# Self-attention scores in windows of 16 tokens, with the probabilities spread by DMA

**Profile.** How to read it: one execution, slowest core, us unless ns; L and a number is a source line. 1 busy time by engine, 2 the same in 40 slices (tenths; PEclk the granted TensorE clock), 3 DMA queues, 4 the chain that set the end, 5 groups by cost and what they waited for, 6 DMA issues and landing times.

```text
span 1775.9 us, 36923 instructions
## 1 busy us (share of the span) xinstructions
PE 1635.2 (92%) x12279; PEld 1314.4 (74%) x12310; DVE 1140.6 (64%) x2091; ACT 1027.2 (58%) x1716; POOL 1174.5 (66%) x892
## 2 busy tenths in 40 slices
PE   5369999999999999999999999999999999999997
PEld 4257778777777877777777777877777787777775
DVE  5247585766758666675766758576675856667643
ACT  2235656565566555656555565656556656565654
POOL 4556676666667667676766667676666766666665
PEclk9579999999999999999999999999999999999999
DMA  2310010100001000000100001010000100000000
GB/s 74 103 30 7 2 27 2 20 7 12 14 0 26 0 19 8 9 17 0 23 3 16 11 8 19 0 20 7 13 14 0 26 0 19 7 1 17 0 6 7
DMA packets 105557, 26.27 MB, mean 15 GB/s; under 512 B 81906, under 2 KB 103348, under 8 KB 105524
## 3 DMA queue, kind: packets, MB, share of 16 engines
q1 hardware_dynamic: 104288, 25.41, 6.4%
q10 hardware_dynamic: 1236, 0.44, 0.1%
HBM read 13.22 MB, written 4.19 MB: 10 GB/s over the span
## 4 chain that ended last, share of the span: by engine, by line
PE 61%; issue 16%; POOL 12%; ACT 5%; DVE 3%; SPq 2%; ACTq 1%; DMA 0%; POOLq 0%; DVEq 0%
PE pair L395 9%; PE ring L548 9%; POOL hL L1072 9%; PE ring L550 8%; PE ring L549 8%; PE y_ps L548 5%; PE y_ps L549 4%; PE y_ps L550 4%; PE pair L476 2%; PE ring L543 2%; PE pair L393 1%; DVE late L887 1%; ACT hH L723 1%; ACT L675 1%; SPq L345 1%
## 5 line engine op out<-in xcount | busy, mean ns | idle before, releaser
L1072 POOL TENSOR_TENSOR hL<-sh,hH 128x512 fp32r<-128x512 f32 x512 | 660.3, 1291 | 443.0 <-ACT hH L723 443.0
L758 ACT ACTIVATE sh<-ring 128x512 f32<-128x512 f32 x512 | 306.6, 599 | 450.3 <-PE ring L550 441.0
L983 DVE TENSOR_TENSOR sh<-sh,ring 128x512 f32<-128x512 f32 x512 | 347.0, 680 | 251.6 <-PE ring L550 242.3
L723 ACT CAST hH<-sh 128x512 fp32r<-128x512 f32 x512 | 313.6, 612 | 56.4 <-DVE sh L983 51.7
L548 PE MATMUL ring<-x2H,wH 128*128 128x512 f32 x512 | 219.1, 428 | 26.2 <-ACT sh L758 15.4
L548 PE MATMUL y_ps<-hH,wH 128*128 128x512 f32 x512 | 225.4, 440 | 17.9 <-POOL hL L1072 17.9
L548 PE MATMUL ring<-xsH,wH 128*128 128x512 f32 x512 | 219.4, 428 | 0.0
L395 PE MATMUL pair<-late,qo 128*128 128x128 f32 x1152 | 191.3, 312 | 17.8 <-ACT vS L669 14.8
L550 PE MATMUL y_ps<-hH,wL 128*128 128x512 f32 x512 | 201.9, 394 | 0.0
L549 PE MATMUL y_ps<-hL,wH 128*128 128x512 f32 x512 | 201.8, 394 | 0.0
L550 PE MATMUL ring<-xsH,wL 128*128 128x512 f32 x512 | 201.6, 394 | 0.0
(11 more groups left out here) (135 smaller groups left out, 2736.7 us busy)
## 6 DMA issues: line engine op xcount, KB each, us to landing
Vst<-vS SPq DMA_DIRECT2D x448, 16.0 KB, 1.8
x_in<-in_x SPq DMA_DIRECT2D x16, 256.0 KB, 3.0
out<-yo SPq DMA_DIRECT2D x16, 256.0 KB, 2.3
sh<-in_w_gate SPq DMA_DIRECT2D x8, 256.0 KB, 3.5
Vst<-vS SPq DMA_DIRECT2D x128, 5.5 KB
sh<-in_w_up SPq DMA_DIRECT2D x8, 256.0 KB, 2.9
sh<-in_w_down SPq DMA_DIRECT2D x8, 256.0 KB, 2.9
ctx_in<-in_ctx SPq DMA_DIRECT2D x16, 115.5 KB
```

The source lines that it names most:

```text
L723: sc.copy(hH[:, n % 2, :], sh[:, n % 4, :]).then_inc(hH_ready, 1)
L758: sc.activation(sh[:, n % 4, :], ring[GATE_BANK[n % FC]][:, :], ACT.Silu).then_inc(silu_ready, 1)
L983: ve.tensor_tensor(sh[:, n % 4, :], sh[:, n % 4, :], ring[UP_BANK[n % FC]][:, :], ALU.mult)\
L1072: po.tensor_tensor(hL[:, n % 4, :], sh[:, n % 4, :], hH[:, n % 2, :].bitcast(F32), ALU.subtract)\
```

**Starting point.**

| what | value |
|---|---|
| time, median of 3 runs | 1778.49 us (1777.84 to 1778.81) |
| the profiled execution's own time | 1777.75 us |
| its span | 1775.9 us |
| mean granted TensorE clock | 0.979 |
| TensorE busy | 1635.2 us, 92% |
| weight loads busy | 1314.4 us, 74% |
| VectorE busy | 1140.6 us, 64% |
| ScalarE busy | 1027.2 us, 58% |
| GpSimd busy | 1174.5 us, 66% |
| DMA packets | 105557, 26.27 MB |

**Reference program.**

```python
def _chunk_attention(x, Wq, bq, Wk, bk, Wv, bv, chunk):     # chunk = 16, 16 heads of width 8
    xr = x.reshape(B * nC, chunk, D)
    q, k, v = heads(_linear(xr, Wq, bq)), heads(_linear(xr, Wk, bk)), heads(_linear(xr, Wv, bv))
    attn = softmax(einsum('bhqd,bhkd->bhqk', q, k) * SCALE, axis=-1)
    return einsum('bhqk,bhkd->bhqd', attn, v)               # back to (B, L, D)
local_out = _chunk_attention(x, ...)
atrous_out = _chunk_attention(x in the order 0,3,6,.. 1,4,7,.. 2,5,8,.., ...)
self_out = _linear(local_out + atrous_out, Wo, bo)
...
x = layernorm(x + self_out)
x = layernorm(x + cross_attention(x, ctx))
g, u = einsum('bsh,ehf->ebsf', x, w_gate), einsum('bsh,ehf->ebsf', x, w_up)
x = layernorm(x + einsum('ebsh,bse->bsh', (silu(g) * u) @ w_down, cw))    # cw from two routers
```

**Modification.** The queries of one window of 16 tokens meet only the 16 keys of that window. A score block of 128x128 becomes two products of 64 rows by 64 columns, written to the two halves of the partitions; the mask products and their constants go. The scores, exponentials and probabilities hold half as many elements, and each pass takes two sequences at once. Before the transposes, eight DMAs for each two sequences spread the probabilities, in runs of 16 numbers (64 bytes), into `Pw`, a buffer of zeros in which query and key of different windows meet a zero. `Pw` is filled with zeros from a tensor in HBM once for each group. The transposes and the products with the values keep their sizes. The places of the steps are set anew, and SyncE now walks the same table, so that loads, spreads and the store have places in it too.

```diff
 AT = {
-    "PE": {... ("sc_last",): (2, 1), ("sc", 0, 0): (2, 2),
-        ("sc", 0, 1): (2, 2), ("sc", 1, 0): (3, 2), ("sc", 1, 1): (5, 0), ("sc", 2, 0): (5, 0),
-        ("sc", 2, 1): (5, 1), ("sc", 3, 0): (6, 0), ("sc", 3, 1): (6, 0), ("av", 0, "L"): (9, 0),
-        ("av", 0, "A"): (9, 2), ("av", 1, "L"): (10, 0), ("av", 1, "A"): (12, 1), ("av", 2, "L"): (12, 1),
-        ("av", 2, "A"): (12, 1), ("av", 3, "L"): (12, 1), ("av", 3, "A"): (12, 1), ("kv",): (13, 1),
+    "PE": {... ("sc_last",): (2, 1), ("sc", 0): (2, 1),
+        ("sc", 1): (3, 0), ("sc", 2): (6, 0), ("sc", 3): (6, 2), ("av", 0, "L"): (11, 2), ("av", 0, "A"): (13, 2),
+        ("av", 1, "L"): (14, 0), ("av", 1, "A"): (14, 0), ("av", 2, "L"): (15, 0), ("av", 2, "A"): (15, 0),
+        ("av", 3, "L"): (15, 0), ("av", 3, "A"): (15, 0), ("kv",): (15, 0), ("wo",): (15, 1), ...
-    "ACT": {... ("exps", 0): (5, 2), ("exps", 2): (8, 2),
+    "ACT": {... ("exps", 0): (5, 0), ("exps", 1): (7, 0),
-    "DVE": {... ("sc_last",): (3, 0), ("sc", 0, 1): (3, 2), ("sc", 1, 1): (4, 1),
-        ("rs", 0): (5, 2), ("sc", 2, 1): (6, 0), ("sc", 3, 1): (7, 0), ("tr", 0): (7, 1), ("rs", 1): (8, 0),
-        ("rs", 2): (8, 1), ("tr", 1): (8, 2), ("rs", 3): (10, 1), ("tr", 2): (10, 1), ("tr", 3): (10, 2),
+    "DVE": {... ("sc_last",): (2, 1), ("sm", 0): (5, 0), ("rs", 0): (5, 1),
+        ("sm", 1): (7, 0), ("rs", 1): (7, 2), ("tr", 0): (10, 1), ("tr", 1): (11, 0), ("tr", 2): (14, 0),
+        ("tr", 3): (14, 0), ("wo",): (15, 1), ...
-    "POOL": {... ("qe", 3): (4, 2), ("nm", 0): (5, 2), ("nm", 1): (8, 2), ("nm", 2): (8, 2), ("nm", 3): (10, 1),
+    "POOL": {... ("qe", 2): (5, 1), ("qe", 3): (6, 0), ("nm", 0): (6, 2), ("nm", 1): (8, 2), ...
+    "SP": {("xl",): (0, 0), ("zr",): (0, 2), ("vd", "L"): (0, 2), ("vd", "A"): (4, 0), ("pd", 0): (6, 2),
+        ("pd", 1): (8, 2), ("st",): (19, 2)}}
...
+            def run_att(g, first=False, last=False, before=None):
+                def step(name, args):
...
+                    elif name == "zr" and not first:
+                        sp.wait_ge(x2L_ready, g)
+                        sp.dma_start(big[:, n_s:2 * n_s], zeros).then_inc(zeros_in, 16)
...
+                    elif name == "pd":
+                        p, = args
+                        if p:
+                            sp.wait_ge(pt_ready, T * g + 2)
+                        sp.wait_ge(pn_ready[p], g + 1)
+                        v = S[:, 2 * p:2 * p + 2].rearrange("p b j g k -> p (b j g) k")
+                        for s in range(WIN):
+                            for h in range(QUAD):
+                                at = BLK * h + CHUNK * s
+                                src = CHUNK * (QUAD * s + h)
+                                sp.dma_start(Pw[at:at + CHUNK, :, :, s, :].rearrange("p b c k -> p (b c) k"),
+                                             v[src:src + CHUNK]).then_inc(p_in, 16)
...
+                    elif name == "piece" and args[0] + 4 < PIECES:
+                        n, = args
+                        sp.wait_ge(piece_lo, n + 1)
+                        load_piece(n + 4)
...
-                def scores(bank, operands):
-
-                    nc_pe.matmul(bank, mrow[:, :], mcol[:, :], start=True, stop=False)
-                    for n, (q, k) in enumerate(operands):
-                        ins = nc_pe.matmul(bank[:, n * P:(n + 1) * P], q, k, start=False, stop=(n == len(operands) - 1))
+                def scores(bank, b, j, q):
+
+                    for s in range(WIN):
+                        ins = nc_pe.matmul(bank[BLK * 2 * s:BLK * 2 * (s + 1)], q[s], keys(Kq[:, :, b, :], j, s),
+                                           start=True, stop=True)
                     return ins
...
                     elif name == "tr":
                         b, = args
-                        dve.wait_ge(pn_ready, T * g + b + 1)
+                        dve.wait_ge(p_in, 16 * WIN * QUAD * (2 * g + b // 2 + 1))
...
-                     S[:, b].rearrange("p g j k -> p (g j k)")).then_inc(pt_ready, 1)
+                     Pw[:, b % 2].rearrange("p c w k -> p (c w k)")).then_inc(pt_ready, 1)
```

More of the change, by code:

```diff
@@ L45 @@
 EPS = 1e-5
-MASKED = -1e30
 BANK = 512
 SBLK = 8
+WIN = 2
 C_ID = 0
@@ L54 @@
 C_KEEP = C_HEADQ + QUAD
-C_MROW = C_KEEP
-C_MCOL = C_MROW + P
-C_ALL = C_MCOL + BANK
+C_ALL = C_KEEP
 def block_tokens(j):
@@ L75, in constants @@
     c[:, C_HEADQ:C_HEADQ + QUAD] = np.arange(QUAD)[None] == (p[:, None] % 32) // HD
[L76 to L80, removed]
-    return c
-JOBS = ["xt", "qk", "vn", "sc_last"] + [f"sc{b}" for b in range(T)]
-JOBS += ["av", "kv", "wo", "x1t", "qx", "sx", "pt", "ax", "x2t", "rt"]
+    return c
+JOBS = ["xt", "qk", "vn", "sc_last", "sc0", "sc1", "av", "kv", "wo", "x1t", "qx", "sx", "pt", "ax", "x2t", "rt"]
 assert len(JOBS) % 2 == 0
@@ L139 @@
 GATE_BANK, UP_BANK, XS_BANK = (0, 2, 2, 1), (1, 0, 0, 2), 1
-DVE_ATT_LINKS = 26
+DVE_ATT_LINKS = 22
 DVE_FFN_LINKS = 3
@@ L221, in build_decoder @@
         qo = sb("qo", [P, (2 * SBLK + T) * P])
-        Qbd = qo[:, 0:2 * SBLK * P].rearrange("p (b j h k) -> p b j h k", b=2, j=SBLK, h=QUAD)
-        Qbd_last = qo[:, 2 * SBLK * P:].rearrange("p (b h k) -> p b h k", b=T, h=QUAD)
+        Qbd = qo[:, 0:2 * SBLK * P].rearrange("p (b w h k) -> p b w h k", b=2, w=SBLK * WIN, h=QUAD)
+        Qbd_last = qo[:, 2 * SBLK * P:].rearrange("p (w h k) -> p w h k", w=T * WIN, h=QUAD)
         oT = qo[:, 0:TOK].rearrange("p (b t) -> p b t", b=T)
         big = sb("big", [P, T * NQ * NBLK * BLK])
-        S = big[:, :].rearrange("p (b g j k) -> p b g j k", b=T, g=NQ, j=NBLK)
+        n_s = T * NBLK * NQ * CHUNK
+        S = big[:, 0:n_s].rearrange("p (b j g k) -> p b j g k", b=T, j=NBLK, g=NQ)
+        Pw = big[:, n_s:2 * n_s].rearrange("p (s c w k) -> p s c w k", s=2, c=NBLK * NQ, w=WIN)
         ctxT = sb("ctxT", [DC, T * LC])
@@ L241, in build_decoder @@
         x2 = sb("x2", [P, T, P])
-        cst_in = big[:, 0:C_ALL - C_KEEP]
-        smax = sb("smax", [P, SBLK * NQ])
-        prec = sb("prec", [P, 2, NQ * NBLK])
+        smax = sb("smax", [P, 2 * SBLK * NQ])
+        prec = sb("prec", [P, 2 * NQ * NBLK])
         bst = sb("bst", [P, T, 6])
@@ L257, in build_decoder @@
         csum, crec = sb("csum", [P, T]), sb("crec", [P, T])
-        params_in = sem("params_in")
+        zeros = nc.dram_tensor("zeros", [P, n_s], F32, kind="Internal").ap()
+        params_in, zeros_out, zeros_in = sem("params_in"), sem("zeros_out"), sem("zeros_in")
         piece_in = [sem(f"piece_in{n}") for n in range(4)]
@@ L267, in build_decoder @@
         qbd_ready, qlast_ready, vS_ready = sem("qbd_ready"), sem("qlast_ready"), sem("vS_ready")
-        vloc_in, vatr_in, av_done = sem("vloc_in"), sem("vatr_in"), sem("av_done")
+        vloc_in, vatr_in, av_done, sc_done = (sem(n) for n in ("vloc_in", "vatr_in", "av_done", "sc_done"))
+        p_in = sem("p_in")
         ctxT_ready, kx_ready, vx_ready = sem("ctxT_ready"), sem("kx_ready"), sem("vx_ready")
         s_ready, p_ready, pt_ready = sem("s_ready"), sem("p_ready"), sem("pt_ready")
-        prec_ready, pn_ready, oT_ready = sem("prec_ready"), sem("pn_ready"), sem("oT_ready")
+        prec_ready, oT_ready = sem("prec_ready"), sem("oT_ready")
+        pn_ready = [sem("pn_ready0"), sem("pn_ready1")]
         var_ready, rstd_ready = sem("var_ready"), sem("rstd_ready")
@@ L300, in walk, with no_ffn, keys @@
                     run_att("piece", (n,))
-        def tokens(view, j):
+        def no_ffn(n, place):
+            pass
+        def keys(view, j, s):
             if j < NLOC:
[L305 to L311, removed]
+                return view[..., BLK * j + CHUNK * s:BLK * j + CHUNK * (s + 1)]
+            at = j - NLOC + DIL * CHUNK * s if j < NLOC + DIL else j - NLOC - DIL + DIL * BLK + s
+            return view[..., at:at + DIL * (CHUNK - 1) + 1:DIL]
         block = stack.enter_context(nc.Block())
@@ L317, in _ @@
         def _(sp):
-            for dst, src in ((cs[:, :], cst[:, 0:C_KEEP]), (cst_in, cst[:, C_KEEP:C_ALL]),
+            for dst, src in ((cs[:, :], cst[:, 0:C_KEEP]),
                              (cols[:, 0:1], bq), (cols[:, 1:2], bk), (cols[:, 2:3], bv),
@@ L324, in _, with load, load_piece @@
                 sp.dma_start(dst, src).then_inc(params_in, 16)
[L326 to L329, removed]
+            def load(g):
                 sp.dma_start(x_in[:, :, :], x[bass.ds(g * T, T)].rearrange("b t d -> t b d")).then_inc(x_loaded, 16)
                 sp.dma_start(ctx_in[:, :, :], ctx[bass.ds(g * T, T)].rearrange("b t d -> t b d")).then_inc(ctx_loaded, 16)
-            def store(f):
-                sp.wait_ge(out_ready, f + 1)
-                sp.dma_start(out[bass.ds(f * T, T)].rearrange("b t d -> t b d"), yo[:, :, :]).then_inc(out_stored, 16)
[L337 to L360, removed]
+            def load_piece(n):
                 m, e = n // E, n % E
@@ L364, in _, with store @@
                 sp.dma_start(dst, src).then_inc(piece_in[n % 4], 16)
```

(182 more changed lines are left out.)

22 lines of the change are left out of this document (9 added, 13 removed), and 24 rows, old and new, of the table AT.

**Estimate beforehand.** The matmul engine, busy 92% of the span, was taken as the bound; 1778 us less 77 us for masks and smaller scores, plus 12 us in the first group, gave 1713 us, range 1668 to 1775 us.

**Outcome.** Slower: a run takes 10.5% more time than it did.

The changed kernel takes 1964.92 us (1963.79 to 1970.97, 4 runs) against 1778.65 us (1777.84 to 1779.12, 4 runs) before: a ratio of 1.1055, 95% interval 1.1032 to 1.1078. It is 186 us slower, outside the forecast range. The profiled execution has a span of 1969.1 us at a mean granted clock of 0.916.

The account below looks back on a forecast made before the run.

Parts of the forecast that it names:

- That TensorE bounds the kernel and that fewer score products shorten it: Attention scores on TensorE: dropped masks and halved products save 3.6 to 6 us per group, taken as 4.8, 77 us over 16.
- the 5 to 7.4 us that were put for them: Scores on TensorE: 72 half blocks per group, each two to three times a small value product, replacing 9 us per group.
- a charge of 12 us at the start: First group: weight pieces queue behind the attention steps, adding 12 us to the run.
- That the spreads just fit between their places: Probability spreads before VectorE's transposes: about 9 us each, fitting the 3.7 and three chunks of 3.3 us.
- The start: Spread of the scaled probabilities on SyncE: no term for value DMAs queued ahead of it.
- The length: Spread for each two sequences: 9,216 packets at about 13 ns, 7.3 us, plus landing of 1.8 us, about 9 us.
- The room: Places of transposes: first 3.7 chunks of 3.3 us behind its spread, third three chunks behind the second transpose.
- The other side: Strongest rival: spreads take 19 us, VectorE stands at both waits, 15 us lost per group, near 1950 us; slower 0.15.

**Why the prediction was wrong.**

The main cause: the new DMAs that spread the probabilities among zeros come too late for the transposes, and VectorE, which takes its instructions in order, holds up the feed-forward work until they have landed. Without these DMAs, and all else unchanged, the kernel took 1717.2 us; with them 1964.9 us. That is 248 us lost on top of a gain of 60 us.

- **That TensorE bounds the kernel and that fewer score products shorten it.** Right in its mechanism, and the total came near partly by luck. The forecast of that side was 77 us less 12 us for the first group, 65 us net; the kernel without the spreads gained 60 us. The 72 half products take 6.0 us per group, inside the 5 to 7.4 us that were put for them, and the mask products, 2 us per group, are gone. Without the spreads a group takes 101.8 us against 105.3 us before, so 3.4 us gained and not 4.8, some 55 us over 16 groups and not 77. Some of what was removed turned up as waiting of TensorE for GpSimd ahead of the down-projection of the feed-forward part, 49.4 us over the run against 17.9 us before. The two misses of this side, too much gained per group and a charge of 12 us at the start that did not appear without the spreads, nearly cancel.
- **That the spreads just fit between their places.** This is the step that failed. It took a spread of 9 us, started as soon as the probabilities were scaled, in a room of 12 us before the first transposes and 10 us before the second ones. All three terms were mis-sized: the start, the length and the room.
- **The start.** The sum left out what SyncE's queue was doing. SyncE issues 40 DMAs of value rows ahead of the spread, 28.7 us from 610.8 to 639.5 us, while the probabilities were ready at 634.6 us. Before the change the same DMAs took 28.3 us, and only the value products needed them, later. With 23 of the 40 left out the kernel took 1884.6 us, 80 us less. The Trainium skill, "DMA: Bandwidth & Descriptors", section "Issuing engines are not separate DMA queues", calls the time on the sequencer to initiate a DMA usually small relative to the DMA itself. Here it was not small: 28.7 us for 40 DMAs, 0.72 us of the queue for each, beside 1.9 us from issue to landing, and the measurement decides.
- **The length.** The forecast estimated 9,216 packets over 16 engines at 13 ns as 7.3 us (its own factors give 7.5 us). The cost of a packet was about right: 5,227 packets in 6 us at a share of 0.594 of 16 engines are 10.9 ns each. But the 16 engines were never all at work (in the 5 us windows that lie inside spreads the share was 0.54 to 0.74), the queue took 1.08 us for each DMA of 1,152 packets instead of 0.60 us, and the landing took 4.8 us instead of 1.8 us. Whether the queue was slow by itself or held back by the transfers is not separated. A spread took 12.5 us, not 9. With 128 packets in each DMA the kernel took 1792.7 us; with all the bytes in long runs 1804.4 us. So it was the packets and not the bytes. The Trainium skill says on the same page, under "Why small descriptors are slow (HBM only)", that SBUF-to-SBUF transfers do not suffer the penalty of small descriptors. The runs differ for this shape: between the same buffers, the same 72 KB landed in 2.5 us as long runs and in 4.8 us as runs of 64 bytes.
- **The room.** The forecast counted 3.7 and 3 chunks of 3.3 us, a 32nd of the group each, and so took the mean over all its chunks. In the kernel without the spreads the first transposes followed 7.7 us after their probabilities were ready, and the third 7.1 us after the second. So even a spread of 9 us that started at once would have come 1 to 2 us late at both waits. In one group of the changed kernel the first room was 7.8 us, and the wait of 9.6 us is the sum of the three terms: a start 4.9 us late, plus 12.5 us, less 7.8 us.
- **The serial chain.** The second spread reuses the buffer of the first and waits for its transposes, so a spread that was too long was paid for twice, 9.6 and 4.2 us in that group.
- **The clock.** Left out of the sum. During the first wait TensorE stood for 8.4 us, and its granted clock fell to 0.50, the level of 1.2 GHz; the feed-forward products after it went 0.43 us apart instead of 0.23. Over the run TensorE was busy 42.8 us longer than in the kernel without the spreads, for the same instructions, beside 211.6 us more of idle time. With 23 value DMAs left out the waits were shorter and the busy time was the same, so there the clock gave nothing back.
- **The other side.** A spread of 19 us, limited in its making, and 15 us lost per group, near 1950 us, was given as the strongest rival. The measured groups of 116.8 us lie 15.0 us above the 101.8 us without spreads, at a spread of 12.5 us rather than 19. So the loss per group was as the rival had it, and that number is in part luck: the spread was shorter, but it started late and had less room.
- **The first groups.** The charge of 12 us for weight loads behind the attention steps of the first group was mis-sized. The stretch up to the 13 counted groups took 217 us before, 204 us without the spreads, 221 us with 128 packets in each spread DMA, and 251 us in the changed kernel. So it grew by 33 us, and the growth came with the spreads and most of it with their packets.

With both cuts made at once, 128 packets in each spread DMA and 17 of the 40 value DMAs, the kernel took 1720.5 us, 3.3 us more than without any spreads. Nothing large is left unexplained. Not tried: issuing the spreads from another engine, buffers for all four sequences, and later places for the transposes. Whether the whole spread can be kept at no loss stays open. How much of the growth of the first stretch went through late weight loads, and how much through the transposes' waits, was not separated.

**What to carry to other kernels.**

A DMA on a timed path is costed from three things: what its issuing queue still has to issue ahead of it, its own issue and packets, and its landing. The share of DMA engine time, 20% over the run here, showed none of them. The room for it is read from the trace at the place where it stands, and not from the mean length of a chunk. Count packets before bytes, and put short DMAs that someone waits for ahead of long series that nobody needs yet. Here the engines took their instructions in order, a wait on one of them stopped the others, and TensorE came back at its lower clock, so the cost was more than the wait.

**What the runs showed of the hardware.**

- The issue of an SBUF-to-SBUF DMA of the probabilities on SyncE's queue took 0.60 us for 128 packets, 0.59 us for 72 KB in long runs, and 1.08 us for 1,152 packets of 64 bytes (medians). The landings were 1.9, 2.5 and 4.8 us.
- The long runs still used much engine time: 16.2% of the 16 engines' span, against 20.2% with packets of 64 bytes, 10.5% with 128 packets in each DMA, and 9.7% without spreads. The kernel's time hardly followed that share: at 16.2% it took 1804.4 us, at 10.5% 1792.7 us.
- A score product of 64 rows by 64 columns took 0.084 us, where a block of 128 by 128 took 0.22 us: two halves are 0.17 us.
